# Cross-attention and FP4 feed-forward on one core: a third addition per head on GpSimd, fewer sum matmuls on TensorE, and one tile of maxima issued earlier

### Which function is being tuned?

```python
x = x + xattn(layernorm(x), ctx, ctx)      # softmax(q k^T / sqrt(32)) v, then the output projection
x = x + ffn(layernorm(x))                  # fp4 quantise-dequantise in blocks of 16 of inputs and weights
# ffn: down(silu(gate(y)) * up(y)), each linear on quantised input and weight
probs = softmax(scores)                    # the kernel: exp(scores - max), its sum over keys, division later
```

### What was edited?

In groups 0, 2 and 3 of the first seven batches GpSimd makes three additions per head: chunks 0 and 1 plus 2 and 3, that plus 4 and 5 (448 elements each), and then the two halves of the result (224 elements). TensorE multiplies that one chunk by the ones. Group 1, and all groups of the last batch, keep two chunks (group 0 of the last batch had three). `half_sum` shrinks from three chunks to two. The third early tile of maxima is issued between the products and the wait for the sums.

```diff
-        half_sum = sb("half_sum", [CH, HG, 3 * SQ])
+        half_sum = sb("half_sum", [CH, HG, 2 * SQ])
...
-        SUM_CHUNKS = (HALF, 2, 2, 2)
+        SUM_CHUNKS = (1, 2, 1, 1)
+
+        def sum_chunks(g, last):
+            return 2 if last else SUM_CHUNKS[g]
+        ADDS_UP_TO = [sum(3 - SUM_CHUNKS[i] for i in range(g)) for g in range(G + 1)]
+        ADDED = ADDS_UP_TO[G]
...
-            def half_sums(b, h):
-
-                pool.wait_ge(probs_ready, b * (G * PAIRS) + (HALF * h + HALF))
-                nc.gpsimd.tensor_tensor(half_sum[:, h, :], probs[:, h, 0:3 * SQ],
-                                        probs[:, h, 3 * SQ:6 * SQ], ALU.add).then_inc(sums_ready, 1)
-
-            def pair_sums(b, g, h):
-
-                n = b * ((G - 1) * HG) + ((g - 1) * HG + h)
+            def pair_sums(b, g, h, last):
+
+                n = b * (ADDED * HG) + (g * HG + h if last else ADDS_UP_TO[g] * HG + h * (3 - SUM_CHUNKS[g]))
                 two = half_sum[:, h, 0:2 * SQ]
                 pool.wait_ge(probs_ready, b * (G * PAIRS) + (PAIRS * g + HALF * h + 2))
                 nc.gpsimd.tensor_tensor(two, probs[:, h, 0:2 * SQ], probs[:, h, 2 * SQ:4 * SQ], ALU.add
                                         ).then_inc(pool_added, 1)
                 pool.wait_ge(probs_ready, b * (G * PAIRS) + (PAIRS * g + HALF * h + HALF))
                 pool.wait_ge(pool_added, n + 1)
+                whole = sum_chunks(g, last) == 1
                 nc.gpsimd.tensor_tensor(two, two, probs[:, h, 4 * SQ:6 * SQ], ALU.add
-                                        ).then_inc(sums_ready, 1)
+                                        ).then_inc(pool_added if whole else sums_ready, 1)
+                if whole:
+                    pool.wait_ge(pool_added, n + 2)
+                    nc.gpsimd.tensor_tensor(half_sum[:, h, 0:SQ], half_sum[:, h, 0:SQ],
+                                            half_sum[:, h, SQ:2 * SQ], ALU.add).then_inc(sums_ready, 1)
...
-                    half_sums(b, h)
+                    pair_sums(b, 0, h, last)
...
-                        pair_sums(b, g, h)
+                        pair_sums(b, g, h, last)
...
+                    if has_early(g, last):
+                        for n in range(EARLY_FIRST, EARLY):
+                            early(n)
                     if last and g == G - 1:
                         pe.wait_ge(sums_ready, sums_count(b, g, HG - 2))
                         pe.wait_ge(last_sum_ready, 1)
                     else:
                         pe.wait_ge(sums_ready, sums_count(b, g, HG - 1))
-                    chunks = SUM_CHUNKS[g]
+                    chunks = sum_chunks(g, last)
                     for c in range(chunks):
                         for h in range(HG):
                             last_mm = nc.tensor.matmul(side_banks[bank][h * DK:(h + 1) * DK, SQ:2 * SQ],
                                                        ones[:, :], half_sum[:, h, c * SQ:(c + 1) * SQ],
                                                        start=(c == 0), stop=(c == chunks - 1))
                     last_mm.then_inc(pv_done, 1)
-                    if has_early(g, last):
-                        for n in range(EARLY_FIRST, EARLY):
-                            early(n)
```

### What does the profiler show before the change?

The page is one execution under the profiler, slowest core; times in us unless marked ns, Lnnn a source line. Parts: engine busy times, 40 slices in busy tenths (PEclk is TensorE's granted clock), DMA queues, the critical chain, the costliest instruction groups (busy, mean ns, idle before and its releaser), DMA issues. The chain is left out here.

```text
span 1100.9 us, 21119 instructions
## 1 busy us (share of the span) xinstructions
PE 1043.5 (95%) x7196; PEld 881.5 (80%) x7196; DVE 718.0 (65%) x1066; ACT 510.3 (46%) x931; POOL 560.4 (51%) x440
## 2 busy tenths in 40 slices
PE   6987999999999999999999967889999999999996
PEld 5986888888888888888888845677888888888885
DVE  6936667667666676685765746687666666666643
ACT  4532654655656546556565436552333333333321
POOL 3331665665757657657576477454344444444211
PEclk9998999999999999999999988899999999999998
DMA  8576256265372652644726552521111111111000
GB/s 289 193 210 171 79 164 171 67 172 145 104 206 81 173 159 75 170 140 114 207 66 175 157 205 68 182 72 58 58 59 58 57 57 57 57 57 57 29 20 29
DMA packets 93213, 128.49 MB, mean 117 GB/s; under 512 B 13680, under 2 KB 52976, under 8 KB 93168
## 3 DMA queue, kind: packets, MB, share of 16 engines
q1 hardware_dynamic: 93168, 127.90, 39.8%
HBM read 63.53 MB, written 27.23 MB: 82 GB/s over the span
## 5 line engine op out<-in xcount | busy, mean ns | idle before, releaser
L1122 DVE TENSOR_REDUCE mx<-max_banks 112x1 f32<-112x752 f32 x256 | 231.6, 935 | 95.5 <-PE max_banks L1243 95.5
L1051 ACT ACTIVATE probs<-score_bank 125x448 f32<-125x448 f32 x384 | 203.4, 542 | 85.1 <-PE score_bank L1264 81.7
L934 POOL TENSOR_TENSOR half_sum<-probs 125x448 f32<-125x448 f32 x95 | 109.6, 1154 | 76.1 <-ACT probs L1051 75.5
L938 POOL TENSOR_TENSOR half_sum<-half_sum,probs 125x448 f32<-125x448 f32 x95 | 109.2, 1150 | 9.2 <-ACT probs L1051 0.4
L282 POOL TENSOR_TENSOR code_h<-raw_buf,ninv_h 128x1408 f32<-128x1408 f32 x14 | 37.8, 2697 | 123.2 <-DVE ninv_h L274 123.2
L229 PE MATMUL side_bank<-ctx_buf,early_w 128*128 128x376 f32 (+1 forms) x256 | 89.5, 350 | 3.3 <-POOL ones L911 3.3
L231 PE MATMUL side_bank<-ctx_buf,early_w 128*128 128x376 f32 (+1 forms) x256 | 86.7, 339 | 0.0
L230 PE MATMUL side_bank<-ctx_buf,early_w 128*128 128x376 f32 (+1 forms) x256 | 86.6, 338 | 0.0
L229 PE MATMUL side_bank<-early_w,ctx_buf 128*125 128x512 f32 (+1 forms) x200 | 80.7, 404 | 2.1 <-DVE att_lo L171 2.1
L1409 PE MATMUL side_bank<-probs,v_sb 125*32 125x224 f32 x1536 | 82.6, 365 | 0.0
L1264 PEld LDWEIGHTS score_bank<-qstack,ks_buf 98*125 98x125 f32 x384 | 69.2, 190 | 16.2 <-ACT probs L1051 7.7
(11 more groups left out here) (163 smaller groups left out, 2673.8 us busy)
## 6 DMA issues: line engine op xcount, KB each, us to landing
raw_buf<-ctxT SPq DMA_DIRECT2D x8, 1500.0 KB, 7.3
ks_buf<-kT_hi SPq DMA_DIRECT2D x128, 93.8 KB, 2.2
late_kstack<-kT_hi SPq DMA_DIRECT2D x128, 93.8 KB, 2.2
qstack<-q_s SPq DMA_DIRECT2D x96, 112.0 KB, 2.4
wt<-w_items SPq DMA_DIRECT2D x8, 1024.0 KB, 6.2
w_s<-w_T SPq DMA_DIRECT2D x32, 256.0 KB, 2.1
ks_buf<-kT_lo SPq DMA_DIRECT2D x64, 93.8 KB, 2.2
late_kstack<-kT_lo SPq DMA_DIRECT2D x64, 93.8 KB, 2.2
```

Source lines behind the costliest of these rows:

```text
L934: nc.gpsimd.tensor_tensor(two, probs[:, h, 0:2 * SQ], probs[:, h, 2 * SQ:4 * SQ], ALU.add).then_inc(pool_added, 1)
L938: nc.gpsimd.tensor_tensor(two, two, probs[:, h, 4 * SQ:6 * SQ], ALU.add).then_inc(sums_ready, 1)
L1051: nc.scalar.activation(probs[:, h, 2 * cp * SQ:2 * (cp + 1) * SQ], score_banks[(HALF * h + cp) % 2][0:CH, 0:2 * SQ], ACT.Exp, scale=SCORE_ ...
L1122: nc.vector.reduce_max(mx[:, 2 * h + t:2 * h + t + 1], max_banks[0:QT, t, :, 0:KH], AX.XY).then_inc(max_ready, 1)
```

### How long did it take before?

| what | before |
|---|---|
| device time, three runs | 1103.35, 1105.90, 1105.78 us, median 1105.78 |
| profiled execution: time, span | 1102.66 us, 1100.9 us |
| granted TensorE clock, mean | 0.978 of full speed |
| TensorE busy | 1043.5 us (95%) |
| VectorE busy | 718.0 us (65%) |
| ScalarE busy | 510.3 us (46%) |
| GpSimd busy | 560.4 us (51%) |
| GpSimd L934 and L938, additions of 448 | 109.6 and 109.2 us, 95 each, 1154 and 1150 ns |
| ScalarE L1003 waiting for the sums of TensorE | 87.1 us in 32 waits |

### Faster or slower?

Slower: a run takes 5.5% more time than it did.

The kernel became slower: 1165.2 us (median of four runs, 1164.45 to 1166.77) against 1105.47 us (four runs), a ratio of 1.0546 with a 95% interval of 1.0528 to 1.0565. The profiled execution took 1164.45 us, span 1162.7 us; the mean granted clock fell from 0.978 to 0.96. I had forecast slower, but by 20 us; it was 60.

What follows compares the result with a forecast made beforehand. TensorE's in-order issue was taken as the bound: 1.7 us of matmuls freed per batch, outweighed by late GpSimd sums, about 2.8 us net loss, seven times 20 us on 1105.47, giving 1125 us, range 1115 to 1133.

Steps and rivals of the forecast that it cites:

- The main cause: Groups 2 and 3: GpSimd's four folds add 2.8 us in a row, so sums reach TensorE late, outweighing 0.43 of matmuls saved.
- a loss of 0.9 and 1.5 us per batch: Groups 2 and 3: sums late by 1.3 and 1.9 us, less 0.43 of saved matmuls each.
- perhaps 0.2 of latency on each: Groups 2 and 3: release latency adds perhaps 0.2 us to each group's loss.
- the whole forecast: All groups over seven batches: about 2.8 us lost per batch, 20 us in total.
- the moved tile, which the forecast had at no extra cost: Early tile of maxima on TensorE: costs about 0.4 us as before, but now covers that much of a wait.
- group 0 as "about zero": Group 0: 0.7 us of TensorE wait eats the 0.87 us of saved sum matmuls, net about zero per batch.
- the 0.7 of the forecast: TensorE's wait in group 0: last head 1.4 us longer, less 0.3 of slack and 0.4 for the tile.
- That group 1 keeps its time: Group 1: it keeps its sums, with no gain or loss counted.
- The gain of up to 0.4 us in the last batch: Last batch, which folds nothing: gains up to 0.4 us.

### Why the direction was right and the size wrong

The kernel went from 1105.47 to 1165.2 us; 1125 was forecast, in a range of 1115 to 1133. The cause is that TensorE stands still until GpSimd's longer sums are done, 1.2 to 2.8 us in each of the three groups that fold, and that its clock falls to half behind the longer of these waits. Below, a stage is the time from the start of one group's products to the start of the next group's, and the fold is GpSimd's third addition.

**The main cause holds as forecast.** GpSimd finishes the sums later than TensorE needs them, and TensorE, which has nothing to do meanwhile, stands still longer than the saved matmuls took. In groups 2 and 3 the sizes were nearly right too. The forecast gave a loss of 0.9 and 1.5 us per batch, with perhaps 0.2 of latency on each; the stages without a fall of the clock measured 1.0 (14.89 against 13.86) and 1.8 (31.50 against 29.71). Over the seven batches that fold this is 20 us, the whole forecast. Some of that agreement is luck: about 0.3 of the 1.8 and 0.1 of the 1.0 come from the moved tile, which the forecast had at no extra cost. The fold takes 0.65 us, where 0.66 had been worked out from the longer additions.

**The step that failed first: group 0 as "about zero".** The last head of group 0 was said to take 1.15 + 1.15 + 0.66 us. Its first addition took 3.06, because VectorE was splitting the next batch's context in those microseconds, and two instructions of 1.77 us together held GpSimd up for about their length. Before the change the single addition started at 416.98 and the split at 418.07; they met for 0.55 us, and it was the split that got longer, 2.19 us instead of 1.77. The longer sums of the earlier heads and the moment of the new addition put the two on top of each other, and now GpSimd was the one held up. TensorE waited 2.79 us instead of the 0.7 of the forecast. With the split moved behind the last sum the addition took 1.14 us, the wait 0.89, and the stage 15.11 us against 14.84 before: the zero of the forecast was good to 0.3 us for a group 0 without the collision. The Trainium skill, page SBUF — State Buffer, section "Who interferes with whom", says that a VectorE instruction with two SBUF inputs contends with a GpSimd instruction that reads SBUF, and that the port pair they share is an exclusive lock. By that rule an addition that lets the split pass takes its own time plus the split's, 1.15 + 1.77 = 2.92 us; the trace agrees, with 3.06, though by its row GpSimd's addition had begun 0.31 us ahead of the split.

**The term that was missing: TensorE's clock after a wait.** The forecast counted a wait at its length. Behind group 0's wait of 2.8 us the granted clock fell to 0.50 in all seven batches, and behind group 3's 1.75 us in five of seven. Each fall costs 1.5 to 1.6 us: with folds in group 0 alone the same stage with the same wait took 18.52 us in a batch with a fall and 16.98 in one without. With the waits of groups 0 and 3 filled by repeated products, the clock stayed at 1.00 behind them and the kernel took 1151.27 us, 14 us less with more work. The Trainium skill, page TensorE: Matmul & The Clock Gate, section "What's actually happening", says that the engine's default is a throttled clock and that activity releases it; the traces agree in that they show 1.00 in the kept-busy stages and 0.50 around the ends of waits, but not behind every wait.

**The sum as it should have been**, from the stages of the seven batches: groups 2 and 3 about 20 us as forecast; group 0's wait, less its saved matmuls, 7 x 2.15 (16.99 - 14.84) = 15 us; the clock about 20 us (12 behind group 0, where in one batch it stayed at half for longer and the stage took 19.78 us, and 8 behind group 3); about 4 us more ahead of group 0's products, where TensorE waits for VectorE's row of maxima (0.67 in six batches, between 32.17 us at full clock and the 31.50 measured with group 0 unfolded). VectorE's last instruction ahead of that row took 1.52 us beside GpSimd's new additions, 0.69 before; that this meeting is the cause was not tried by itself. Together 59 of the 60 us.

**What else held, and what did not.** That group 1 keeps its time was right (14.48 against 14.45 us for the stage of its sums). That the moved tile costs the same as before was right only where a stage has slack: 0.03 us behind group 0 (14.87 against 14.84, with folds in groups 2 and 3 alone). With folds in group 0 alone it cost 0.1 behind group 2 (13.97 against 13.86) and about 0.3 behind group 3. The gain of up to 0.4 us in the last batch isn't seen: in its group 0 TensorE waited 0.81 us for GpSimd's second addition, where it had not waited before.

### What carries over to other kernels?

Moving work from a full engine to one that looks half idle pays only if that engine's chain ends before the full engine reaches the result: compare the two end times at that place, not the busy shares. Where the moved work takes a new place in time, look at what the neighbour engines run in that very microsecond; a GpSimd addition beside two VectorE instructions with both inputs in SBUF took the length of all three here. And a wait of TensorE may cost more than its length: price it also by what its clock does behind it.

### What did the runs show of the hardware beyond what was expected?

- GpSimd's addition of 448 elements from SBUF took 3.06 us beside VectorE's two subtractions of SBUF tiles, 1.15 without them. Which engine lost differed: in the kernel before, where an addition of 672 elements had begun 1.09 us ahead of the split, the split took 2.19 us instead of 1.77; in the changed kernel, where the addition of 448 had begun 0.31 us ahead, the addition was held up and the split kept its 1.77.
- The fall of TensorE's clock behind a wait isn't the same from batch to batch. In one profiled execution of each kernel it fell behind waits of about 1.8 us in 5, 2 and 4 of seven batches, behind 2.8 us in 13 of 14, behind 1.5 us in one of four, and behind 1.2 us (24 waits) and 0.9 us (seven) in none. It began between 0.6 us before the end of the wait and 1.7 us after it. In group 0's wait of the changed kernel's sixth batch it began inside the wait; this stretch, in which TensorE ran no matmul, reads 0.61:

```profile
537.90:538.70 0.80, 0.00 (x0) 0.00 (x1) 0.00 (x0) 0.00 (x0) 0.72 (x3) 0.61 0.00 0
```
